# Third layer's products with the weights held in the array, and transposed back

### What is the reference?

```python
# third layer (_L2_gnn_ref); feat = relu(layernorm(x))
deg = jnp.maximum(segment_sum(ones, src, N), 1.0)
self_term = feat @ W1
inter = self_term[src] + feat[src] * feat[dst] @ W2
msg = inter / jnp.sqrt(deg[src] * deg[dst])[:, None]
agg = segment_sum(msg, dst, N)
embed = self_term + agg
x = x + leaky_relu(embed, negative_slope=0.01)
```

### Which lines change?

The weights become the stationary operand and the 500 nodes of a chunk move. The own product (64 features by 500 nodes) goes to partitions 0 to 63 of a PSUM bank, the neighbours' product to partitions 64 to 127 of the same bank. ScalarE copies both in one instruction to `product` in SBUF. A turn later TensorE transposes them back, four transposes of 128 by 125, each giving 125 nodes by 128 columns, of which VectorE reads columns 0 to 63 as `own` and 64 to 127 as `nbr`. `product` lies in `hT`, with two slots. The loops of the three engines get one turn of lag.

```diff
+        product = [hT[:, k * CN:(k + 1) * CN] for k in range(2)]
...
 (ScalarE)
             def stage_operands(at):
-                c = at(0)
-                act.wait_ge(s_pb, NC + c.n + 1)
-                act.wait_ge(s_hg, c.n + 1)
-                act.activation(col[c.slot][0:D, :], ps[4 + c.slot][0:D, 0:CN], ACT.Copy)
-                act.activation(by_block(gcol[c.slot][0:D, :]), agg_chunk(c.n), ACT.Copy).then_inc(s_stg, 1)
-            turns(act, NC, 2, 0, 0, stage_operands)
+                p, c = at(-1), at(0)
+                if c:
+                    act.wait_ge(s_pa, NC + c.n - 1)
+                    act.wait_ge(s_hg, c.n + 1)
+                    act.activation(col[c.slot][0:D, :], ps[4 + c.slot][0:D, 0:CN], ACT.Copy)
+                    act.activation(by_block(gcol[c.slot][0:D, :]), agg_chunk(c.n), ACT.Copy).then_inc(s_stg, 1)
+                if p:
+                    act.wait_ge(s_pa, NC + p.n + 1)
+                    act.wait_ge(s_pb, NC + p.n + 1)
+                    act.activation(product[p.slot], ps[p.slot][:, 0:CN], ACT.Copy).then_inc(s_pe, 1)
+            turns(act, NC, 2, 0, 1, stage_operands, peel=1)
...
 (VectorE, post2)
-                    dve.wait_ge(s_pb, NC + n.n + 1)
+                    dve.wait_ge(s_pa, NC + n.n - 1)
...
-                    own, nbr = ps[c.slot][0:P_NODE, 0:CF], ps[2 + c.slot][0:P_NODE, 0:CF]
+                    own, nbr = (by_block(ps[2 + c.slot][0:P_NODE, :])[:, :, o:o + D] for o in (0, D))
...
 (TensorE, products)
-                ahead, c = at(1), at(0)
+                ahead, c, p = at(1), at(0), at(-1)
                 if ahead:
                     wait_for(pe, s_stg, ahead.n - 1)
                     wait_for(pe, s_hg, ahead.n - 1)
                     transpose_h(2, ahead)
-                if not c:
-                    return
-                own, nbr = ps[c.slot], ps[2 + c.slot]
-                pe.wait_ge(s_stg, c.n + 1)
-                pe.wait_ge(s_hg, c.n + 1)
-                pe.wait_ge(s_t2, c.n + 1)
-                for j in range(CB):
-                    nodes, out = slice(j * P_NODE, (j + 1) * P_NODE), slice(j * D, (j + 1) * D)
-                    T.matmul(own[0:P_NODE, out], col[c.slot][0:D, nodes], bi_W[0:D, :], start=True, stop=True)
-                    ins = T.matmul(nbr[0:P_NODE, out], gcol[c.slot][:, nodes], bi_W[:, :], start=True, stop=True)
-                ins.then_inc(s_pb, 1)
-            turns(pe, NC, 2, 1, 0, products, peel=1)
+                if c:
+                    pe.wait_ge(s_stg, c.n + 1)
+                    pe.wait_ge(s_hg, c.n + 1)
+                    pe.wait_ge(s_pe, NC + c.n - 1)
+                    pe.sem_inc(s_go, 1)
+                    T.matmul(ps[c.slot][0:D, 0:CN], bi_W[0:D, :], col[c.slot][0:D, :], start=True, stop=True)
+                    T.matmul(ps[c.slot][D:2 * D, 0:CN], bi_W[:, :], gcol[c.slot][:, :], start=True, stop=True)\
+                     .then_inc(s_pa, 1)
+                if p:
+                    pe.wait_ge(s_pe, NC + p.n + 1)
+                    pe.wait_ge(s_t2, p.n + 1)
+                    pe.sem_inc(s_go, 1)
+                    for j in range(CB):
+                        ins = T.transpose(ps[2 + p.slot][0:P_NODE, j * P:(j + 1) * P],
+                                          product[p.slot][:, j * P_NODE:(j + 1) * P_NODE], ident[:, :])
+                    ins.then_inc(s_pb, 1)
+            turns(pe, NC, 2, 1, 1, products, peel=1)
```

More of the change, by code:

```diff
@@ L512, in gnn_layers @@
         s_ub = sem("update_with_bias")
-        s_pa = sem("conv_product_ready")
+        s_pa = sem("feature_major_product_ready")
         s_pm = sem("conv_clamped")
-        s_pe = sem("conv_exp")
+        s_pe = sem("feature_major_product_read")
         s_pl = sem("conv_log")
@@ L1927, in post2 @@
                 if c:
-                    own, nbr = ps[c.slot][0:P_NODE, 0:CF], ps[2 + c.slot][0:P_NODE, 0:CF]
+                    own, nbr = (by_block(ps[2 + c.slot][0:P_NODE, :])[:, :, o:o + D] for o in (0, D))
                     t = hn[c.slot][:, :]
                     dve.wait_ge(s_pb, NC + c.n + 3)
-                    V.tensor_tensor(by_block(t), by_block(nbr), spread(rs_deg[:, bass.ds(c.n * CB, CB)], D), ALU.mult)\
+                    V.tensor_tensor(by_block(t), nbr, spread(rs_deg[:, bass.ds(c.n * CB, CB)], D), ALU.mult)\
                      .then_inc(s_t1, 1)
                     dve.wait_ge(s_t1, c.n + 1)
-                    V.tensor_tensor(t, t, own, ALU.add).then_inc(s_t2, 1)
+                    V.tensor_tensor(by_block(t), by_block(t), own, ALU.add).then_inc(s_t2, 1)
                     dve.wait_ge(s_t2, c.n + 3)
@@ L1939, in post2 @@
                 layer_stats(3, at(-1))
-            turns(dve, NC, 2, 2, 1, post2)
+            turns(dve, NC, 2, 2, 1, post2, peel=1)
             make_table(3)
```

### What did one profiled run look like?

The page is one execution under the profiler, slowest core; times in us unless marked ns, Lnnn a source line. Parts: engine busy times, 40 slices in busy tenths (PEclk is TensorE's granted clock), DMA queues, the critical chain, the costliest instruction groups (busy, mean ns, idle before and its releaser), DMA issues.

```text
span 6808.1 us, 117280 instructions
## 1 busy us (share of the span) xinstructions
PE 4811.7 (71%) x29174; PEld 3508.9 (52%) x29174; DVE 4544.0 (67%) x14141; ACT 3302.1 (49%) x10964; POOL 4625.4 (68%) x3991
## 2 busy tenths in 40 slices
PE   3777677777666656777787467778885777777774
PEld 2555555555555535544432354444575666666663
DVE  7788888888766564444556644555556888888884
ACT  1444444444444436555554322222235777777771
POOL 3677777777777617777771377777505888888880
PEclk9878878778888756788896578888757788888785
DMA  1422222222222112232220223322113444444443
GB/s 44 129 50 50 49 49 49 50 49 49 48 48 47 40 31 63 62 63 62 61 59 23 74 63 64 66 62 61 43 30 51 53 51 53 51 51 51 53 48 115
DMA packets 415473, 376.95 MB, mean 55 GB/s; under 512 B 216186, under 2 KB 319878, under 8 KB 414700
## 3 DMA queue, kind: packets, MB, share of 16 engines
q0 software_dynamic: 215616, 129.75, 17.2%
q1 hardware_dynamic: 195408, 240.44, 11.0%
q10 hardware_dynamic: 3926, 0.89, 0.1%
HBM read 307.43 MB, written 63.33 MB: 54 GB/s over the span
## 4 chain that ended last, share of the span: by engine, by line
DMA 28%; PE 23%; POOL 21%; issue 16%; DVE 7%; ACT 2%; DVEq 1%; SPq 1%; POOLq 0%; ACTq 0%
POOL gath L860 16%; DMA gath<-table,idx 16%; DMA acc<-aggT,to_idx 10%; PE ps L2217 7%; POOL acc L920 5%; PE ps L2291 2%; PE ps L2306 2%; PE ps L2309 2%; DMA aggT<-acc_cells 1%; DMA table<-work 1%; PE ps L2171 1%; PE ps L2203 1%; PE ps L2458 1%; PE ps L2457 1%; PE ps L2188 1%
## 5 line engine op out<-in xcount | busy, mean ns | idle before, releaser
L860 POOL DMA_INDIRECT gath<-table,idx x3156 | 3284.9, 1041 | 1188.3 <-issue 1104.4
L920 POOL DMA_INDIRECT acc<-aggT,to_idx x796 | 1246.3, 1566 | 517.5 <-ACT aggT L1221 289.4
L2217 PE MATMUL ps<-onehot,gath 128*64 128x128 f32 x3184 | 545.1, 327 | 505.2 <-DMA gath<-table,idx 504.3
L1755 DVE TENSOR_SCALAR work<-iota_w,hT 128x32 bf16<-128x32 f16 (+11 forms) x2400 | 578.3, 302 | 294.3 <-PE ps L2309 291.5
L2217 PEld LDWEIGHTS ps<-onehot,gath 128*64 128x64 f32 x3184 | 438.5, 166 | 563.6 <-DMA gath<-table,idx 560.1
L2217 PE MATMUL ps<-onehot,hT 128*64 128x128 f32 x3128 | 526.8, 324 | 250.2 <-DVE hT L1648 212.6
L1156 ACT ACTIVATE cells_h<-ps 128x384 bf16<-128x384 f32 x1200 | 559.4, 480 | 289.0 <-PE ps L2291 286.8
L1621 DVE TENSOR_TENSOR onehot<-iota_f,dst_rel 128x512 f32<-128x512 f32 x988 | 673.1, 681 | 0.0
L1743 DVE TENSOR_SCALAR hT<-hT,part_no 125x1280 bf16<-125x1280 f16 x240 | 139.6, 582 | 777.2 <-PE ps L2291 551.4
L2217 PEld LDWEIGHTS ps<-onehot,hT 128*64 128x64 f32 x3128 | 426.2, 166 | 351.1 <-DVE hT L1648 271.4
L1063 ACT ACTIVATE idx<-src_f 128x4 int32<-128x4 f32 (+1 forms) x789 | 158.4, 201 | 915.6 <-DMA gath<-table,idx 910.1
(11 more groups left out here) (326 smaller groups left out, 11147.7 us busy)
## 6 DMA issues: line engine op xcount, KB each, us to landing
hT<-cell_rows SPq DMA_DIRECT2D x240, 312.5 KB
gath<-table,idx POOLq DMA_INDIRECT x3156, 2.6
hT<-in_edge_attr SPq DMA_DIRECT2D x390, 128.0 KB
aggT<-cell_dst SPq DMA_DIRECT2D x100, 384.0 KB
acc<-zeros SPq DMA_DIRECT2D x104, 125.0 KB
acc<-aggT,to_idx POOLq DMA_INDIRECT x796, 3.2
table<-work SPq DMA_DIRECT2D x100, 125.0 KB
aggT<-acc SPq DMA_DIRECT2D x100, 125.0 KB
```

The source lines that it names most:

```text
L860: nc.gpsimd.indirect_dma_start(out=gath[g.slot][:, j * D:(j + 1) * D], out_offset=None, in_=table[L][:, :], in_offset=bass.IndirectOffsetO ...
L920: nc.gpsimd.indirect_dma_start(out=acc[j][:, :], out_offset=bass.IndirectOffsetOnAxis(ap=to_idx[g.slot][:, j:j + 1], axis=0), in_=total[g. ...
L1755: ins = V.tensor_scalar(dst_cell[q % RING][:, e * WMAX:e * WMAX + w], iota_w[:, 0:w], dst_slot[:, c:c + 1], None, ALU.is_equal)
L2217: ins = T.matmul(to, rows[:, j * D:(j + 1) * D], onehot[slot][:, j * WINDOW:(j + 1) * WINDOW], start=(j == 0), stop=(j == TILES - 1))
```

### What were the times without the change?

| | us |
|---|---|
| median of 3 runs | 6806.51 |
| lowest, highest | 6802.82, 6809.55 |
| the profiled execution's own time | 6810.0 |
| its span in the trace | 6808.1 |
| PE busy in the span | 4811.7 (71%) |
| DVE busy | 4544.0 (67%) |
| ACT busy | 3302.1 (49%) |
| POOL busy | 4625.4 (68%) |

### What was predicted before the run?

TensorE at 1.2 GHz was taken to bound the changed stage. Likeliest +5 us for the turns, 1 or 2 us for lag and -10 us for a partly raised clock led to 6802 us, range 6774 to 6820.

### Faster or slower?

Change in run time: -0.34%.

| | before | after |
|---|---|---|
| median, us | 6808.56 (11 runs) | 6789.03 (11 runs) |
| lowest to highest, us | 6802.82 to 6818.86 | 6773.17 to 6793.96 |
| the profiled execution's own time, us | 6810.0 | 6787.85 |
| its span in the trace, us | 6808.1 | 6786.1 |
| PE busy in the span, us | 4811.7 | 4780.7 |

The ratio of the times is 0.9966, with a 95% interval of 0.9957 to 0.9975: faster by 0.34%, some 20 to 23 us.

The account below looks back on a forecast made before the run.

Parts of the forecast that it names:

- staying within 0.2%: Whole kernel: time within 0.2% of before, chance 0.51, against 0.36 for faster and 0.13 for slower.
- TensorE sets the pace of the stage: Changed stage: TensorE bounds it, busy 140.46 of 141.00 us, with DVE at 81.64 and ACT at 38.00.
- The turn at 1.2 GHz: One chunk's turn in the changed stage: 5.5 to 6.1 us against 5.70, over 25 turns -5 to +10, likeliest +5.
- a gap between groups: Second layer's hidden product: some 0.35 us of its 2.03 us, up to the next transposes, was taken as idle gap.
- ScalarE's extra copy is hidden: Changed stage: the new 128x500 copy adds no time, ACT going from 1.5 to 2.1 us a turn.
- The extra turn of lag: End of the changed stage: one more turn of lag costs 1 or 2 us.
- The turn at 2.4 GHz: Changed stage at 2.4 GHz throughout: DVE and hand-overs bound a turn near 4 us, saving some 40 us.
- How much of the stage would run at 2.4 GHz: Changed stage: the clock rises in some turns only; a quarter of the 40 us saving was taken, -10 us.
- The reason given for the rise: Changed stage: two 500-column products in a row lie between one between transposes (0.50) and back-to-back ones (0.94); some turns rise.
- The way to the slower side: Changed stage stays at 1.2 GHz, hand-overs cost 0.35 us each, new transposes 0.3 each: turn 6.3 us, kernel 6822 us.

### Why was the prediction right, and where it was off?

The change made the kernel 0.34% faster (6808.56 to 6789.03 us, ratio 0.9957 to 0.9975). The main cause is TensorE's granted clock in the changed stage, which went from 0.50 (1.2 GHz) to a mean of 0.77 between 1.2 and 2.4 GHz. The new layout by itself gained nothing: with the two wide products set apart by transposes and the neighbours' product cut from 128 to 64 array rows, the clock stayed at 0.50, and the ratio to the kernel before was 1.0 (0.9991 to 1.0008). With the same order and that product on 128 rows the clock was 0.93 and the kernel took 6766.36 us, ratio 0.9932. The time of 6789 us lay in the range of 6774 to 6820 us; the likeliest 6802 us was 13 us too high, and staying within 0.2% had been called likelier than the gain.

Point by point:

- TensorE sets the pace of the stage: right. It was busy 140.46 of 141.00 us before, and when the clock rose the stage fell from 141 to 120 us. DVE's busy time there hardly changed (81.64 to 80.26 us).
- The turn at 1.2 GHz was put at 5.5 to 6.1 us against 5.70 before, over the stage likeliest a loss of 5 us. It measured 5.70 us in the changed kernel, the same as before, so that term was 0. The sum came out: 3.72 us for the two products against 3.73, 0.98 us for the transposes of `h` against 0.97, and 1.0 us for the new transposes, with no gap beside it, against 0.8 to 1.4. For the two products that was in part luck. The first was priced at 2.03 us, with some 0.35 us of it called a gap between groups, and the second at 1.7 us; each measured 1.86 us. The trace shows no such gap. The 0.38 us that stands before the load of the hidden product's weights is idle time of the weight loads alone; TensorE's products and transposes ran on without a pause (72.81 of 73.00 us busy in that stage), and the product's own line has no idle time in brackets:

```profile
3651.25 2.10 PE L2419 MATMUL ps<-aggT,gin_W 64*128 x2
```

- ScalarE's extra copy is hidden: right. ACT's busy time in the stage went from 38.00 to 49.89 us, and the run held at 0.50 lost nothing by it; at 2.4 GHz ScalarE still waits for VectorE's product before its next copy, 2.36 us in the line below. The extra turn of lag, put at 1 or 2 us, showed as some 0.8 us: with a third product added and the clock at 0.50, the time from the stage's first product to the next stage's first transpose, less 25 times the 1.86 us of that product, was 150.2 us against 149.4.

```profile
4904.40 0.58 ACT L1215 ACTIVATE work<-ps 64x500 f32<-64x500 f32 x1 [2.36 <-DVE onehot L1931]
```

- The turn at 2.4 GHz was put near 4 us, bound by hand-overs: right, 4.11 us, TensorE waiting for ScalarE's copy of the sums, and 4.0 us on average where the clock stayed up, with the two products set apart.
- How much of the stage would run at 2.4 GHz is the step that was mis-sized. The prediction gave it a quarter of 40 us, 10 us. A mean of 0.77 between 0.50 and 1.00 means 54% of the time at 2.4 GHz, and the stage fell by 20.1 us. No row stood behind the quarter. Of the 13 us by which the likeliest time was too high, some 10 come from here and some 5 from the turn at 1.2 GHz; against them stand 2 us, by which the kernel before took longer than in the three runs that the prediction started from (6808.56 against 6806.51 us); that the time fell in the range owes something to the width of the range.
- The reason given for the rise was wrong. It was that two products of 500 columns in a row lie between a stage with one (0.50) and a stage with nothing else (0.94). With a third such product, of 64 rows, added behind the two, TensorE was busy 186.78 of 187.00 us and the clock never rose (the kernel took 6858 us, ratio to before 1.0064). With the transposes set between the two products the clock rose more, to 0.93. What the 0.94 stage and the new turn share, and the 0.50 stage lacks, is a wide product on 128 rows: the hidden product of the second layer uses 64 rows, the second product of that layer 128, as its line of the kernel before shows:

```profile
3698.93 2.22 PE L2426 MATMUL ps<-onehot,gin_W 128*64 128x500 f32 x4 [0.38 <-DVE bn_raw L1901]
```

  One such product in a turn is not enough by itself: the turn with the third product added had it too and stayed at 0.50.
- The way to the slower side, 6.3 us a turn at 1.2 GHz, did not come: the turn was 5.70 us, and TensorE stood without a gap between its groups at that clock. That path rested on the gap of 0.35 us that the trace does not show.

That the number of array rows decides is shown for one order of instructions, where cutting the neighbours' product from 128 to 64 rows, and with it half of its multiplications, and nothing else in the kernel took the clock from 0.93 to 0.50. The two were timed on different chips; with both products on the same number of rows, on one chip, it was 0.77 on 128 rows and 0.50 on 64. How rows and time add up to a rise was not found. That the place of the products in the turn counts too is seen (0.77 against 0.93 with the same instructions in another order), but its reason was not found. The Trainium skill says (TensorE: Matmul & The Clock Gate, The HAM clock gate) that 1.2 GHz is the default and that a monitor of how busy the engine has lately been releases 2.4 GHz. These traces do not agree that a busy engine is enough: with the two products apart and the neighbours' product on 64 rows, TensorE was busy 75.00 of 75.00 us at a granted clock of 0.50, and with both products on 128 rows 70.04 of 102.00 us at 0.77. The measurement decides.

### What carries over to other kernels?

Price a change of TensorE work at each clock level apart, with rows measured at that level, and then ask in which share of the stage each level will hold; here the sum at one level was zero and the whole gain was the clock. A stage at a granted clock of 0.50 whose engine looks fully busy can have time to win, down to what the other engines allow (here 149.4 to 110.7 us): look whether its products use half of the array's rows, and try another order of the instructions in a turn, which alone was worth 0.3% here. Compare the traces' granted clock by stretch before crediting a layout.

### What did the runs show of the hardware?

- Array rows matter for the clock. With the same columns moved in the same order, a neighbours' product on 128 rows gave 0.93 in the stage, on 64 rows 0.50. Under the old layout two added products of 500 columns on 128 rows a turn, 88 us of work at 1.2 GHz, raised the clock to 0.79, and the stage took only 17.9 us more (ratio of the kernel 1.0007).
- Adding work can be cheap or dear by the rows it uses: a third product of 500 columns on 64 rows cost some 67 us over the changed kernel (ratio to before 1.0064 against 0.9966), on 128 rows nothing clear (0.9972). That is not the rows' effect on the clock alone: the one on 128 rows ran at the same time as its neighbour, which by estimate (25 times 1.86 us at 1.2 GHz) is worth up to 46.5 us.
- Two products that write different halves of the columns run at the same time when both use 64 rows (starts at 4943.48 and 4943.49 us), or both 128 (4870.44 and 4870.45 us); one on 64 rows and one on 128 follow each other (4888.13 and 4889.99 us). With both on 64 rows that overlap gave a ratio of 0.9956 with the clock at 0.50 all the time. The Trainium skill (TensorEngine Tiling (Array Packing), Key Properties) says that separate tiles work in parallel and that a change of the tiling mode drains the engine. These traces agree with the first. That products on 64 and on 128 rows do not overlap fits the second, but no drain of its own shows: the neighbours' product on 128 rows starts 1.86 us after the own product on 64, and the transposes 1.86 us after that.
- The same instructions in another order moved the clock of a stage from 0.77 to 0.93 and the kernel from 6789 to 6766 us (ratios 0.9966 and 0.9932).
